# Dense attention: the score bias moved from one-row matmuls to VectorE adds, and score matmuls reordered by row half

### Which function is being tuned?

```python
def _L0_attn_ref(x, qkv_w, qkv_b, proj_w, proj_b):
    qkv = jnp.einsum('bsd,ed->bse', x, qkv_w) + qkv_b
    qkv = qkv.reshape(b, s, 3, H, HD)                     # H = 16, HD = 64
    ...
    scores = jnp.einsum('bhqe,bhke->bhqk', q, k) * scale  # scale = 1/8
    attn = jax.nn.softmax(scores, axis=-1)
    out = jnp.einsum('bhqk,bhke->bhqe', attn, v)
    ...
# whole model
x = x + _layernorm(_L0_attn_ref(_layernorm(x), ...))
x = x + _layernorm(_L0_ffn_ref(_layernorm(x), ...))       # 2 layers: local attention, gated FFN
```

### What was edited?

The bias of a head is now spread over 128 partitions by one matmul with a selection matrix for each head and query block, copied to SBUF (`bnegb`, which reuses the tile `sq`), and added by VectorE to two score banks at a time into a new SBUF tile `tmp2`; the Exp reads `tmp2`, and the next scores wait for the add in place of the Exp. The DMA that brought the bias to one partition goes. Scores are issued alternating between the two heads of the pair (row halves); in local attention too, where all four score matmuls of a group now come ahead of the mask matmuls, which stay.

```diff
--- before.py
+++ after.py
@@ -500,7 +500,8 @@
         qto = sb2("qTO", [128, DC, QB], BF16)
         qn = knrm
         bq16 = sb2("bq16", [16, QB], BF16)
-        bneg1 = sb2("bneg1", [1, 8, QB], BF16)
+        bnegb = b.sq
+        tmp2 = sb2("tmp2", [128, 4, QB], F32)
         attb = sb2("attb", [128, DC, QB], BF16)
         sums = b.cast[:, 4:8, 0:512]
         pt = sb2("PTbuf", [128, 8, QB], BF16)
@@ -594,52 +595,62 @@
                 bq16[:], qn[:], kmax[:, 0:1], -1.0, ALU.mult, ALU.mult),
                 waits=[("S", s_qn_prev)] + ([("T", t_rn_prev)] if t_rn_prev else []),
                 inc="V")
-            l_bn = ph.dma("sync", bneg1[0:1, :, :], bq16[0:8, :].unsqueeze(1),
-                          waits=[("V", v_bq)], sem="Lx")
-            l_bn1 = None
             v_oev = None
             v_last_of_pair = {}
             s_expg = {}
+            v_addg = {}
+            v_bb = {}
             t_av = {i: 0 for i in range(8)}
             for c in range(8):
                 obase = 4 + 2 * (c % 2)
+                for par_h in range(2):
+                    h = 2 * c + par_h
+                    bslot = (c % 2) * 2 + par_h
+                    wts = [("V", v_bq)]
+                    if v_addg.get((7, par_h, c - 1)) is not None:
+                        wts.append(("V", v_addg[(7, par_h, c - 1)]))
+                    t_s = ph.op("tensor", lambda e, h=h, par_h=par_h: e.matmul(
+                        pb[:, par_h * 2, :], b.c_selh[:, h * 128:h * 128 + 128],
+                        bq16[:], start=True, stop=True), waits=wts, inc="T")
+                    v_bb[bslot] = ph.op("vector", lambda e, bslot=bslot, par_h=par_h: e.tensor_copy(
+                        bnegb[:, bslot, :], pb[:, par_h * 2, :]), waits=[("T", t_s)], inc="V")
                 t_avl = {}
                 for kg in range(9):
                     if kg < 8:
                         tsm = {}
-                        for par_h in range(2):
-                            h = 2 * c + par_h
-                            for j2 in range(2):
+                        for j2 in range(2):
+                            for par_h in range(2):
                                 kc = 2 * kg + j2
                                 bank = par_h * 2 + j2
                                 waits = []
                                 if s_evq[0] is not None and kg == 0 and par_h == 0 and j2 == 0:
                                     waits += [("S", s_evq[0]), ("S", s_evq[1])]
-                                if c == 0 and kg == 0 and par_h == 0 and j2 == 0:
-                                    waits.append(("Lx", l_bn))
-                                if c == 4 and kg == 0 and par_h == 0 and j2 == 0:
-                                    waits.append(("Lx", l_bn1))
-                                prev_exp = s_expg.get((kg - 1, par_h, c)) or s_expg.get((7, par_h, c - 1))
-                                if prev_exp is not None:
-                                    waits.append(("S", prev_exp))
-                                ph.op("tensor", lambda e, kc=kc, r0=64 * par_h, bank=bank, c=c: e.matmul(
+                                prev_add = v_addg.get((kg - 1, par_h, c)) or v_addg.get((7, par_h, c - 1))
+                                if kg == 0:
+                                    waits.append(("V", v_bb[(c % 2) * 2 + par_h]))
+                                if prev_add is not None:
+                                    waits.append(("V", prev_add))
+                                tsm[par_h] = ph.op("tensor", lambda e, kc=kc, r0=64 * par_h, bank=bank, c=c: e.matmul(
                                     pb[:, bank, :], kT[r0:r0 + 64, c, kc * 128:kc * 128 + 128],
-                                    qto[r0:r0 + 64, c, :], start=True, stop=False,
-                                    tile_position=(r0, 0)), waits=waits)
-                                tsm[(par_h, j2)] = ph.op("tensor", lambda e, bank=bank, h=h: e.matmul(
-                                    pb[:, bank, :], b.c_on[0:1, 0:128],
-                                    bneg1[0:1, h % 8, :], start=False, stop=True), inc="T")
-                        if c == 3 and kg == 7:
-                            l_bn1 = ph.dma("sync", bneg1[0:1, :, :],
-                                           bq16[8:16, :].unsqueeze(1),
-                                           waits=[("T", tsm[(1, 1)])], sem="Lx")
+                                    qto[r0:r0 + 64, c, :], start=True, stop=True,
+                                    tile_position=(r0, 0)), waits=waits, inc="T")
                         for par_h in range(2):
+                            bslot = (c % 2) * 2 + par_h
+                            aw = [("T", tsm[par_h])]
+                            prev_exp = s_expg.get((kg - 1, par_h, c)) or s_expg.get((7, par_h, c - 1))
+                            if prev_exp is not None:
+                                aw.append(("S", prev_exp))
+                            v_addg[(kg, par_h, c)] = ph.op("vector", lambda e, par_h=par_h, bslot=bslot: e.tensor_tensor(
+                                tmp2[:, par_h * 2:par_h * 2 + 2, :],
+                                pb[:, par_h * 2:par_h * 2 + 2, :],
+                                bnegb[:, bslot:bslot + 1, :].broadcast_to([128, 2, QB]),
+                                ALU.add), waits=aw, inc="V")
                             ptbase = (kg % 2) * 4 + par_h * 2
-                            wts = [("T", tsm[(par_h, 0)]), ("T", tsm[(par_h, 1)])]
+                            wts = [("V", v_addg[(kg, par_h, c)])]
                             if t_av[ptbase] or t_av[ptbase + 1]:
                                 wts.append(("T", max(t_av[ptbase], t_av[ptbase + 1])))
                             s_expg[(kg, par_h, c)] = ph.op("scalar", lambda e, par_h=par_h, ptbase=ptbase: e.activation(
-                                pt[:, ptbase:ptbase + 2, :], pb[:, par_h * 2:par_h * 2 + 2, :],
+                                pt[:, ptbase:ptbase + 2, :], tmp2[:, par_h * 2:par_h * 2 + 2, :],
                                 AF.Exp, scale=0.125), waits=wts, inc="S")
                     if kg >= 1:
                         kga = kg - 1
@@ -733,6 +744,10 @@
                 sqw2 = []
                 if c == 0:
                     sqw2 = [("S", s_att[0]), ("S", s_att[1])]
+                    for ph_ in range(2):
+                        la = v_addg.get((7, ph_, 7))
+                        if la is not None:
+                            sqw2.append(("V", la))
                 s_sq1 = ph.op("scalar", lambda e, c=c: e.activation(
                     b.sq[:, c, :], attb[:, c, :], AF.Square),
                     waits=sqw2, inc="S")
@@ -1054,6 +1069,11 @@
                                     pb[:, bank, :], kb[r0:r0 + 64, c, kt * 128:kt * 128 + 128],
                                     qv2[r0:r0 + 64, qpar, c, :], start=True, stop=False,
                                     tile_position=(r0, 0)), waits=waits)
+                        for par_h in range(2):
+                            for j2 in range(2):
+                                ji = 2 * kg + j2
+                                side, j, kt = kts[ji]
+                                bank = par_h * 2 + j2
                                 msk = b.c_ms if side == "self" else b.c_mp
                                 if side == "self":
                                     z0, z1 = 0, 128 * j
```

### What did one profiled run look like?

The page is one execution under the profiler, slowest core; times in us unless marked ns, Lnnn a source line. Parts: engine busy times, 40 slices in busy tenths (PEclk is TensorE's granted clock), DMA queues, the critical chain, the costliest instruction groups (busy, mean ns, idle before and its releaser), DMA issues. The chain is left out here.

```text
span 5557.1 us, 40523 instructions; the slowest of 8 cores (5537.0 to 5557.1 us)
## 1 busy us (share of the span) xinstructions
PE 4123.7 (74%) x11984; PEld 1273.0 (23%) x11984; DVE 1224.3 (22%) x1559; ACT 1245.9 (22%) x1431; POOL 198.1 (4%) x204
## 2 busy tenths in 40 slices
PE   3657996899499859972567676978956777697881
PEld 0211221122122212210122222433411222143330
DVE  2111002000200110015332333222133223322215
ACT  2122332333133223322012113112011211211111
POOL 0000000000100010000000000110100000011110
PEclk7786556555655565555655655998966565598995
DMA  4002001100300030013000000574600000055453
GB/s 94 1 0 19 1 0 16 16 0 1 29 2 1 0 31 0 1 12 94 12 0 1 0 1 8 65 84 57 84 0 1 0 0 1 8 69 57 58 60 121
DMA packets 268745, 139.51 MB, mean 25 GB/s; under 512 B 161824, under 2 KB 252128, under 8 KB 266496
## 3 DMA queue, kind: packets, MB, share of 16 engines
q0 software_dynamic: 255024, 98.88, 15.6%
q1 hardware_dynamic: 13520, 38.04, 2.1%
HBM read 218.80 MB, written 16.78 MB: 42 GB/s over the span
## 5 line engine op out<-in xcount | busy, mean ns | idle before, releaser
L641 ACT ACTIVATE PTbuf<-psD 128x1024 bf16<-128x1024 f32 x512 | 524.3, 1024 | 983.9 <-PE psD L629 983.5
L625 PE MATMUL psD<-qTO,kT 64*128 64x512 bf16 x1024 | 598.0, 584 | 18.0 <-DMA bneg<-bq 14.4
L629 PE MATMUL psD<-bneg,c_on 1*128 1x512 bf16 x1024 | 598.6, 585 | 0.0
L1079 ACT ACTIVATE PTA<-psA,s_cf 128x1024 bf16<-128x1024 f32 x224 | 249.6, 1114 | 1105.1 <-PE psA L1067 1076.5
L657 PE MATMUL psD<-PTbuf,vTM 128*65 128x512 bf16 x1024 | 483.6, 633 | 0.0
L1236 PE MATMUL psF<-xhat,w1b 128*128 128x512 bf16 x1408 | 339.0, 384 | 65.3 <-DVE xhat L1210 59.9
L663 DVE CAST castbuf<-psD 1x512 bf16<-1x512 f32 x32 | 22.0, 688 | 1450.5 <-PE psD L657 1450.5
L1242 PE MATMUL psF<-xhat,w1b 128*128 128x512 bf16 x1408 | 334.1, 380 | 0.0
L1277 PE MATMUL psF<-Gbuf,w2b 128*128 128x512 bf16 x1408 | 309.2, 382 | 16.4 <-DVE Gbuf L1252 8.3
L1053 PE MATMUL psA<-qv,kb 64*128 64x512 bf16 x448 | 256.3, 572 | 8.2 <-DVE x_res L1160 6.1
L1252 DVE SCALAR_TENSOR_TENSOR Gbuf<-psF,s_b1i,gel 128x512 bf16<-128x512 f32 x176 | 132.2, 751 | 500.9 <-ACT gel L1249 500.9
(11 more groups left out here) (199 smaller groups left out, 3166.0 us busy)
## 6 DMA issues: line engine op xcount, KB each, us to landing
w1b<-w1i POOLq DMA_DIRECT2D x88, 512.0 KB, 6.0
w2b<-w2p POOLq DMA_DIRECT2D x32, 704.0 KB, 8.1
x_res<-xT SPq DMA_DIRECT2D x1, 8192.0 KB, 30.5
wQ<-wqT POOLq DMA_DIRECT2D x32, 256.0 KB, 4.6
wP<-projT POOLq DMA_DIRECT2D x32, 256.0 KB, 4.6
xsave<-x_res SPq DMA_DIRECT2D x1, 8192.0 KB, 40.8
xo<-xsave SPq DMA_DIRECT2D x4, 2048.0 KB, 12.7
yT<-tmpo SPq DMA_DIRECT2D x4, 2048.0 KB
```

Source lines behind the costliest of these rows:

```text
L625: ph.op("tensor", lambda e, kc=kc, r0=64 * par_h, bank=bank, c=c: e.matmul(pb[:, bank, :], kT[r0:r0 + 64, c, kc * 128:kc * 128 + 128], qto ...
L629: tsm[(par_h, j2)] = ph.op("tensor", lambda e, bank=bank, h=h: e.matmul(pb[:, bank, :], b.c_on[0:1, 0:128], bneg1[0:1, h % 8, :], start=Fa ...
L641: s_expg[(kg, par_h, c)] = ph.op("scalar", lambda e, par_h=par_h, ptbase=ptbase: e.activation(pt[:, ptbase:ptbase + 2, :], pb[:, par_h * 2 ...
L1079: s_expg[(kg, par_h, c)] = ph.op("scalar", lambda e, par_h=par_h, ptbase=ptbase: e.activation(pt[:, ptbase:ptbase + 2, :], pb[:, par_h * 2 ...
```

### How long did it take before?

| | |
|---|---|
| time, median of 3 runs | 5558.73 us (5556.63 to 5564.73) |
| profiled execution: time, span of the profile | 5558.73 us, 5557.1 us |
| PE / ACT / DVE busy, share of the span | 74% / 22% / 22% |
| dense scores, L625: busy, count | 598.0 us, 1024 |
| dense bias matmuls, L629: busy, count | 598.6 us, 1024 |
| dense AV, L657: busy, count | 483.6 us, 1024 |
| dense Exp, L641: busy, count | 524.3 us, 512 |
| dense copies from PSUM, L663: busy, count, mean of one | 22.0 us, 32, 688 ns |
| PE idle before L625 for the DMA into bneg | 14.4 us, 4 times |
| 1100 to 1300 us (dense attention): PE / ACT / DVE busy, granted TensorE clock | 199.69 / 69.63 / 10.96 us of 200, 0.53 |

### What was expected?

It took a loop of scores and VectorE adds, plus a drain per pair, to bound dense attention: 465 us off there, 14 for the DMA, 40 to 60 local, about 5030 us; set somewhat higher at 5070, range 4960 to 5230.

### Did it help?

Faster: a run takes 9.0% less time than it did.

The kernel after took 5065.86 us (median of 12 runs, 5055.95 to 5123.46). Its ratio to the kernel before is 0.9096, 95% interval 0.9053 to 0.9139, so it is about 9% faster. The profiled executions took 5558.73 and 5063.23 us. The forecast was 5070 us, 4960 to 5230.

The account below looks back on a forecast made before the run.

Parts of the forecast that it names:

- The size of the add: Dense attention, VectorE: a 1024-wide bias add takes 1.22 us, estimated from the slope between 512-wide (0.69) and 4096-wide (4.43) adds.
- The way to lose that it named: Dense attention: wide adds take about 2.4 us each, chunk 6 us with drains on top, some 5750 us; slower given 0.04.
- The chunk: Dense attention: first add after 0.81 us, two adds 2.6, hand-back 0.1; about 3.5 us with row halves at once, else 4.0.
- The drain between head pairs: Dense attention, each pair's end: Exp 1.1, last AVs 1.4, three copies out 2.4, two broadcast copies 1.6; about 6.6 us.
- The pair before: Dense attention before the change: eight chunks of 6.14 us, so 49.1 us for each of 32 head pairs, 1572 us.
- a bias DMA that goes: The wait for the DMA that brought the bias goes too, saving 14 us.
- Local attention: 448 local scores regrouped side by side: 40 to 60 us counted, otherwise about nothing, since masks, VectorE and Exps stay.
- The upper bound the forecast named: Local attention: 224 hidden matmuls of 0.54 us could give up to 120 us.
- its 5030 us: Whole kernel if scores of the two row halves run at once, held 60% likely: about 5030 us.
- side-by-side scores: Dense attention: scores of two row halves run at once, 60% likely; pair 34.6 us, or 38.6 if they follow each other.
- 5210 us for the whole kernel: Whole kernel if scores of the two row halves follow each other: 5210 us.

### Why was the prediction right, and which terms were off?

**The main cause.** In dense attention a chunk (256 keys for a pair of heads, four score matmuls) cost 6.14 us because TensorE ran four scores and four one-row bias matmuls 0.54 us apart and then 1.85 us of AV, the products with the values. The change takes the one-row matmuls off TensorE, the scores of the two heads (row halves 0 to 63 and 64 to 127) run side by side, and a loop through VectorE's adds takes over: 3.66 us, that is 0.96 us from second score to first add, 2.56 of adds and 0.14 from the last add to the next second score. With every add halved the chunk fell from 3.65 to 2.79 us at the same half clock, so the loop is what holds it. Dense attention went from 1541.7 to 1142.3 us; the reordered scores of local attention gave another 92 us of the 495. Next to the adds the new order is no gain in dense attention: with the adds kept and the old order put back the stage took 952 us.

**The size of the add: right.** The forecast had 1.22 us for 1024 columns from the slope between a 512-wide and a 4096-wide operation; measured 1.225 us. The way to lose that it named, adds of 2.4 us, was far off.

**The chunk: 0.15 us too short.** Forecast 3.5 us with the row halves at once, measured 3.65 (median). The wait from second score to first add was put at 0.81 us, the old way from a matmul to its Exp, but the add needs the third score, which starts 0.13 us behind the second: 0.96 us. Over 256 chunks that is about 38 us.

**The drain between head pairs: right.** Between two pairs the adds stop until the results are copied out and the next biases are spread. Forecast 6.6 us, from the Exp, the last AVs, three copies out and two broadcast copies; the trace has 6.3 to 6.7.

**The pair before: too dear.** The forecast took eight chunks of 6.14 us (49.1 us) for every pair. About half of the pairs began with a stretch of 3.4 us at the full clock, in which starts were 0.32 us apart, and took 46.9 to 47.2 us; the others took 49.0 to 49.5, and the mean was 47.9: 32 x 1.2 = 38 us less to save. The sum had 465 us for dense attention and 14 for a bias DMA that goes; less these two errors of 38 us that is 403, and 399 were measured.

**Local attention: counted half.** The forecast had 40 to 60 us; it was 92, and with only that order changed in the kernel before the two stages took 799.6 and 805.0 us, as in the kernel after. The upper bound the forecast named, 120 us, was the better guide: the masks and Exps it held against it did not eat half. So the sum had 80 us too much in dense attention and some 40 too little here, and its 5030 us lay 36 us below the measured 5065.86. The forecast put 40 us on top, for the chance that the row halves would not run at once, and they did: that 5070 us lies within 5 us of the result is luck. The direction, the loop and the size of about 500 us are not.

**What the forecast had wrong about the order.** It credited the side-by-side scores with 0.5 us per chunk in dense attention, 128 us in all, and gave 5210 us for the whole kernel if scores follow each other. The runs show that the two parts of the change do not add up. The regrouped scores alone, with the bias matmuls kept, made dense attention 376 us shorter; the adds with the old order made it 590 us shorter (952 us, the whole kernel 4868.52); both together 399. In the alternating order the second score of a chunk belongs to the other head and waits for the second add, and the third, which the next first add needs, stands behind it in TensorE's queue; so the adds of one chunk do not follow directly on those of the chunk before. Giving the second head's scores banks of their own, with the alternating order kept, brought the adds together (chunk 2.67 us, kernel 4865.63 us). So some 190 us lay in a wait that the forecast had counted as a part of the loop and not seen as avoidable. They did not come from the wait alone, since the granted clock rose when it was gone: without the wait the chunk fell from 3.44 to 2.67 us at the full clock, but at the half clock only from 3.65 to 3.54 with banks of their own, and it rose to 3.75 with the old order.

**What stays open.** The kernels with the old order or with separate banks got a granted clock of 0.77 to 0.81 in dense attention, the change only 0.52 to 0.58. The clock is not what held the change, since its few chunks at the full clock (20) still took 3.44 us; but most of the 190 us need that clock. Why it was granted there was not tested. Adds in one piece are not needed for it: the kernel with halved adds, which stop after every chunk, got 0.81.

The page TensorEngine Tiling (Array Packing) of the Trainium skill, section Key Properties, says that tiles work independently and that changing the tiling mode drains the engine. The trace agrees with the first (three scores in 0.94 us in place of 1.61). It is compatible with the second, though no run shows which mode a one-row matmul runs in: 0.54 to 0.56 us from start to start at each change of matmul kind, 0.43 within a kind.

### What carries over to other kernels?

When a step moves from the full engine to a second one, draw the new loop through both: the time from the last producer the consumer really needs, the consumer, the hand-back; here that gave the chunk to within 0.15 us. Then look at the order of the queue: an instruction that waits for the late consumer must not stand ahead of one that the early consumer needs, or else be given a buffer of its own. Two changes that each help can hinder each other, so time each alone before both are kept.

### What did the runs show of the hardware?

Matmuls of 64 rows on the two row halves overlap: at the half clock 0.13 us lie between the starts of the second and third score of the kernel after, and with the scores regrouped alone, where four could go at once, the two of a pair started 3 to 6 ns apart and the next pair 0.40 us later. A score behind a one-row matmul did not overlap, even on the other half: in the kernel before they started 0.54 us apart. The granted clock of dense attention differed from kernel to kernel: 0.52 before, 0.63 to 0.65 with the scores regrouped alone, 0.80 to 0.81 with the adds and the old order. It does not follow from the order of the matmuls: with the same order it was 0.52 to 0.58 in the change and 0.77 to 0.80 with banks of its own for the second head.
